# Absolute sums of the ternary weights by ScalarE inside the first layer's scans, and no fence behind that layer

**Profile.** One profiled execution on the slowest core, in us unless ns is written; L12 is line 12 of the kernel. 1 busy time (PEld: TensorE's weight loads), 2 busy tenths in 40 slices (PEclk: granted clock), 3 DMA queues, 4 the chain that ended last, 5 costly groups with the idle time before them and its releaser, 6 DMA issues.

```text
span 2447.7 us, 31255 instructions; the slowest of 8 cores (2429.5 to 2447.7 us)
## 1 busy us (share of the span) xinstructions
PE 1970.9 (81%) x9235; PEld 852.1 (35%) x9235; DVE 1170.6 (48%) x1640; ACT 860.0 (35%) x1461; POOL 370.1 (15%) x398
## 2 busy tenths in 40 slices
PE   1666866885897851398899999987677899999999
PEld 0222323332343310143344444443223344444444
DVE  2487587768777625556631333444325431222211
ACT  2524533452453324555532432423223230303010
POOL 3475164235333200000000000000000000000000
PEclk8988988997998975699999999999889999999999
DMA  5677230230241168753321114940000751515151
GB/s 123 130 169 120 58 90 27 75 101 29 65 117 48 53 204 278 228 174 121 119 63 35 35 35 58 107 80 33 1 1 1 147 165 50 180 49 164 65 165 51
DMA packets 81121, 233.18 MB, mean 95 GB/s; under 512 B 8576, under 2 KB 8832, under 8 KB 80384
## 3 DMA queue, kind: packets, MB, share of 16 engines
q1 hardware_dynamic: 66704, 187.86, 24.1%
q0 software_dynamic: 14256, 43.32, 12.3%
HBM read 256.91 MB, written 34.34 MB: 119 GB/s over the span
## 4 chain that ended last, share of the span: by engine, by line
PE 60%; DVE 15%; issue 8%; ACT 8%; DMA 5%; POOL 2%; DVEq 1%; ACTq 0%; SPq 0%; POOLq 0%
PE pB_pk L1246 8%; PE pB_pk L1224 8%; PE pD_pk L1741 7%; PE pD_pk L1727 7%; PE pD_pk L1719 7%; PE pA_pk L941 5%; PE pC_pk L1503 4%; DMA pB_ws<-B_W 4%; DVE pA_cv L640 3%; PE pA_pk L785 3%; PE pC_pk L1532 3%; PE pC_pk L1576 2%; ACT ln_xq L92 2%; POOL pA_S L368 1%; DVE pA_M L692 1%
## 5 line engine op out<-in xcount | busy, mean ns | idle before, releaser
L941 PE MATMUL pA_pk<-ln_xn,pA_wi 128*128 128x512 bf16 x1120 | 274.2, 405 | 74.3 <-ACT pA_raw L455 26.4
L1246 PE MATMUL pB_pk<-pB_hb,pB_w 128*128 128x512 bf16 x1024 | 230.8, 386 | 15.4 <-DVE xr L1187 12.7
L1224 PE MATMUL pB_pk<-ln_xn,pB_w 128*128 128x512 bf16 x1024 | 229.4, 382 | 3.8 <-DVE pB_w L1074 3.8
L941 PEld LDWEIGHTS pA_pk<-ln_xn,pA_wi 128*128 128x128 bf16 x1120 | 112.6, 103 | 230.1 <-issue 120.2
L394 POOL TENSOR_TENSOR pA_el<-pA_hl,pA_el 64x512 bf16<-64x512 bf16 x128 | 164.3, 1284 | 136.4 <-PE pA_pk L825 103.4
L1681 ACT ACTIVATE pD_sg<-pD_pk 128x512 bf16<-128x512 f32 x96 | 57.0, 597 | 360.6 <-PE pD_pk L1719 357.7
L1697 DVE TENSOR_TENSOR pD_hb<-pD_sg,pD_pk 128x512 bf16<-128x512 bf16 x96 | 66.0, 688 | 244.7 <-PE pD_pk L1727 155.9
L1727 PE MATMUL pD_pk<-ln_xn,pD_ring 128*128 128x512 bf16 x768 | 181.4, 379 | 0.0
L1719 PE MATMUL pD_pk<-ln_xn,pD_ring 128*128 128x512 bf16 x768 | 181.4, 379 | 0.0
L1741 PE MATMUL pD_pk<-pD_hb,pD_wd 128*128 128x512 bf16 x768 | 166.4, 379 | 0.0
L1246 PEld LDWEIGHTS pB_pk<-pB_hb,pB_w 128*128 128x128 fp8e4 x1024 | 100.7, 99 | 144.2 <-issue 30.2
(11 more groups left out here) (188 smaller groups left out, 2677.6 us busy)
## 6 DMA issues: line engine op xcount, KB each, us to landing
pB_ws<-B_W SPq DMA_DIRECT2D x128, 512.0 KB, 4.8
pD_ring<-D_wgu_scr SPq DMA_DIRECT2D x96, 512.0 KB, 3.7
pA_wi<-A_wab_scr SPq DMA_DIRECT2D x105, 256.0 KB, 2.7
pA_wo<-A_wob_scr SPq DMA_DIRECT2D x32, 512.0 KB, 3.6
D_wgu_scr<-D_wgu POOLq DMA_DIRECT2D x6, 2048.0 KB, 86.3
pA_wi<-A_wA POOLq DMA_DIRECT2D x35, 256.0 KB, 5.5
A_wab_scr<-pA_wi SPq DMA_DIRECT2D x35, 256.0 KB, 2.7
xr<-x_in SPq DMA_DIRECT2D x4, 2048.0 KB, 38.9
```

What stands on the lines that cost most here:

```text
L941: mm = e.matmul(b.pI[n % 3][:], b.wi[u % NRI][:, k * 128:(k + 1) * 128], g.XN[i % 2][:, k * TN:(k + 1) * TN], start=(k == 0), stop=(k == K ...
L1224: mm = e.matmul(b.pU[(f % 2) * 2 + t][:], b_w8(b, b_place(0, fc), k), xn(g, i, k), start=(k == 0), stop=(k == KC - 1))
L1246: mm = e.matmul(b.pD[t][:], b_w8(b, b_place(1, fc), dm), b_h(b, t, f), start=(f == 0), stop=(f == 7))
```

**Starting point.**

| | us |
|---|---|
| median of 3 runs | 2464.68 (2450.51 to 2716.93) |
| the profiled execution's own time | 2449.2 |
| its span | 2447.7 |
| TensorE busy | 1970.9 (81%) |
| VectorE busy | 1170.6 (48%) |
| ScalarE busy | 860.0 (35%) |

**Reference program.**

```
x = x + mamba(layernorm(x))       # A: projections (4256 columns), conv of 4, scan over T, gate, w_out
x = x + ternary_ffn(layernorm(x)) # B: 1024 -> 4096 -> 1024
x = x + linear_attention(layernorm(x))   # C
x = x + int8_ffn(layernorm(x))           # D

def _ternary(w):
    scale = jnp.maximum(jnp.mean(jnp.abs(w)), 1e-08)
    w_t = jnp.clip(jnp.round(w / scale), -1.0, 1.0)
    return w + jax.lax.stop_gradient(w_t - w)
h = jnp.einsum('bsd,fd->bsf', x, _ternary(W1)) + b1
h = jax.nn.gelu(h, approximate=False)
out = jnp.einsum('bsf,df->bsd', h, _ternary(W2)) + b2
```

**Patch.** The absolute sums leave phase B. ScalarE now starts the load of a piece of 128 x 512 f32 (256 KB) from its own queue and sums one piece behind the exponential of each head group, in all 16 scans: 128 pieces, two buffers. VectorE adds the sums up and makes the thresholds at the end of phase A. The layernorm of B's first tile goes into the projections of A's last tile, that of its second tile into the last output projections. The fence is replaced by waits on the last users of A's buffers that B's overlay. The output projection's weights come in halves (256 KB) in three buffers instead of wholes in two.

```diff
+def a_a_piece(e, g, m):
+    wi, r = divmod(m, NPIECE // 2)
+    e.dma_start(g.b.ws[m % 2][:], g.dB.W[wi][r // 2][:, r % 2 * 512:(r % 2 + 1) * 512]
+                ).then_inc(*g.wpc[m % 2].up(m))
+def a_a_abs(e, g, m):
+    b, ACT = g.b, g.ACT
+    e.wait_ge(*g.wpc[m % 2].at(m))
+    if m:
+        e.wait_ge(*ACT.at("A", "abs", m - 1))
+    e.activation(b.cv[0][:], b.ws[m % 2][:], AF.Abs, accum_out=g.acc[:, m:m + 1]).then_inc(*ACT.up("A", "abs", m))
+    if m + 2 < NPIECE:
+        e.wait_ge(*ACT.at("A", "abs", m))
+        a_a_piece(e, g, m + 2)
 ...
         e.activation(b.Eb[m % 2], b.pE[m % 2][:], AF.Exp).then_inc(*ACT.up("A", "E", i, q, m))
+        a_a_abs(e, g, n * NG + m)
 ...
@@ a_act @@
-            if i + 1 < NT and c < 4:
-                ln_a_cast(e, g, "A", i + 1, 2 * c)
-                ln_a_cast(e, g, "A", i + 1, 2 * c + 1)
+            if c < 4:
+                ln_a_cast(e, g, *LN_ORDER[i + 1], 2 * c)
+                ln_a_cast(e, g, *LN_ORDER[i + 1], 2 * c + 1)
 ...
+    for c in range(KC):
+        ln_a_cast(e, g, "B", 1, c)
+    ln_a_root(e, g, "B", 1)
 ...
@@ a_dve @@
-    for dm in range(KC):
-        a_v_out(e, g, NT - 1, dm, (b.pW, b.peL)[dm % 2])
+    b_v_parts(e, g)
+    a_v_out(e, g, NT - 1, 0, b.pE[0])
+    b_v_thr(e, g)
+    for dm in range(1, KC):
+        if dm == 5:
+            ln_v_var(e, g, "B", 1)
+        a_v_out(e, g, NT - 1, dm, b.pE[dm % 2])
+        for c in range(4 * (dm - 6), 4 * (dm - 5)) if dm >= 6 else ():
+            ln_v_xn(e, g, "B", 1, c, ("A", "in", NT - 1, NGI - 1))
 ...
+def b_entry(e, g):
+    e.wait_ge(*g.PE.at("A", "y", NT - 1, NCH - 1, 3))
+    e.wait_ge(*g.ACT.at("A", "Sb", NT - 1, NCH - 1, 1))
+    e.wait_ge(*g.DVE.at("A", "y", NT - 1, NCH - 1, 3))
+    e.wait_ge(*g.POOL.at("A", "decay", NT - 1, NCH - 1))
 ...
@@ b_sp @@
     for n in range(NSLAB):
+        wi, fc = b_order(n)
         if n >= 4:
-            e.wait_ge(*(g.ACT if n % 2 else DVE).at("B", "abs", n - 4))
-        e.dma_start(b.ws[n % 4][:], d.W[n // NFB][n % NFB]).then_inc(*g.wsd[n % 4].up("abs", n))
 ...
```

More of the change, by code:

```diff
@@ L161, in ln_buffers @@
     g.ksum = sb("ksum", [128, KC], F32)
+    g.acc = sb("acc", [128, NPIECE], F32)
+    g.tot = sb("tot", [128, 2], F32)
+    g.tre = sb("tre", [128, 2], F32)
+    g.tob = sb("tob", [128, 6], BF16)
+    g.thr = sb("thr", [128, 2], F32)
 NCH = 4
@@ L182, in sb @@
         return st.enter_context(nc.sbuf_tensor("pA_" + name, shape, dt))
-    b.h = [sb(f"h{i}", [128, 16 * TN], BF16) for i in range(2)]
+    b.h = [sb(f"h{i}", [128, 16 * TN], BF16) for i in (1, 0)][::-1]
     b.sg = sb("sg", [128, 16 * TN], BF16)
@@ L187, in a_buffers @@
     b.wi = [sb(f"wi{i}", [128, KC * 128], BF16) for i in range(NRI)]
-    b.wo = [sb(f"wo{i}", [128, 16 * 128], BF16) for i in range(2)]
+    b.wo = [sb(f"wo{i}", [128, KC * 128], BF16) for i in range(3)]
     b.E = [sb(f"E{i}", [128, TN], F32) for i in range(2)]
@@ L204, in a_buffers @@
     b.CC = sb("CC", [128, TN], BF16)
-    b.srms = sb("srms", [128, TN], F32)
+    b.ws = [sb(f"ws{i}", [128, 512], F32) for i in range(2)]
     b.tev = sb("tev", [128, 32], F32)
@@ L212, in a_buffers @@
     b.one = sb("one", [128, 128], F32)
-    b.zero = sb("zero", [128, 1], F32)
+    small = sb("small", [128, 4], F32)
+    b.zero, b.negA, b.dtb, b.eps6 = (small[:, n:n + 1] for n in range(4))
     b.caus = sb("caus", [128, 256], BF16)
@@ L218, in a_buffers @@
     b.snsc = sb("snsc", [128, 8], F32)
-    b.negA = sb("negA", [128, 1], F32)
-    b.dtb = sb("dtb", [128, 1], F32)
-    b.eps6 = sb("eps6", [128, 1], F32)
     return b
@@ L310, in a_sp_wo @@
 def a_sp_wo(e, g, i):
-    for dm in range(KC):
-        u = i * KC + dm
+    for half in range(2 * KC):
+        u = i * 2 * KC + half
         if u == 0:
             e.wait_ge(*g.cast_b.at("all"))
-        if u >= 2:
-            e.wait_ge(*g.PE.at("A", "wo", *divmod(u - 2, KC)))
-        e.dma_start(g.b.wo[u % 2][:], g.dA.wob[dm]).then_inc(*g.wod[u % 2].up(u))
+        if u >= 3:
+            e.wait_ge(*g.PE.at("A", "woh", u - 3))
+        e.dma_start(g.b.wo[u % 3][:], g.dA.wob[half // 2][:, half % 2 * 1024:(half % 2 + 1) * 1024]
+                    ).then_inc(*g.wod[u % 3].up(u))
 def a_const(e, g):
@@ L418, in a_a_root @@
     if j:
-        e.wait_ge(*ACT.at("ln", "s", j - 1))
+        e.wait_ge(*DVE.at("ln", "xn", j - 1))
     e.activation(g.msq[:], g.pS1[:], AF.Square, scale=1.0 / D).then_inc(*ACT.up("ln", "msq", j))
@@ L430, in a_a_root @@
     e.wait_ge(*ACT.now())
-    e.activation(b.srms[:], g.msq[:], AF.Exp, scale=-0.5).then_inc(*ACT.up("ln", "s", j))
+    e.activation(g.msq[:], g.msq[:], AF.Exp, scale=-0.5).then_inc(*ACT.up("ln", "s", j))
 def a_act(e, g):
@@ L440, in a_act @@
     a_a_root(e, g, 0)
+    a_a_piece(e, g, 0)
+    a_a_piece(e, g, 1)
     for i in range(NT):
@@ L469, in a_act @@
                 a_a_dec(e, g, i)
-            if i + 1 < NT and c < 4:
-                ln_a_cast(e, g, "A", i + 1, 2 * c)
-                ln_a_cast(e, g, "A", i + 1, 2 * c + 1)
-            if i + 1 < NT and c == 5:
+            if c < 4:
+                ln_a_cast(e, g, *LN_ORDER[i + 1], 2 * c)
+                ln_a_cast(e, g, *LN_ORDER[i + 1], 2 * c + 1)
+            if c == 5 and i + 1 < NT:
                 a_a_root(e, g, i + 1)
+            elif c == 5:
+                e.wait_ge(*POOL.at("A", "res", i, KC - 1))
+                ln_a_root(e, g, "B", 0)
         for q in range(NCH):
             a_a_scan(e, g, i, q)
+    for c in range(KC):
+        ln_a_cast(e, g, "B", 1, c)
+    ln_a_root(e, g, "B", 1)
 def a_a_dt(e, g, i):
@@ L566, in a_v_norm @@
         e.wait_ge(*DVE.now())
-        e.tensor_tensor(b.srms[:], b.srms[:], g.rstd[:], ALU.mult).then_inc(*DVE.up())
+        e.tensor_tensor(g.msq[:], g.msq[:], g.rstd[:], ALU.mult).then_inc(*DVE.up())
         if i:
@@ L575, in a_v_norm @@
     e.wait_ge(*DVE.now())
-    e.scalar_tensor_tensor(g.XN[i % 2][:, c * TN:(c + 1) * TN], t[:], b.snsc[:, c:c + 1], b.srms[:], ALU.mult,
+    e.scalar_tensor_tensor(g.XN[i % 2][:, c * TN:(c + 1) * TN], t[:], b.snsc[:, c:c + 1], g.msq[:], ALU.mult,
                            ALU.mult).then_inc(*DVE.up("xn", "A", i, c))
@@ L764, in a_dve @@
                 a_v_stats(e, g, i + 1)
+            elif c == 5:
+                ln_v_var(e, g, "B", 0)
             a_v_conv(e, g, i, c)
@@ L767, in a_dve @@
                 a_v_norm(e, g, i + 1, c - 6)
+            elif 6 <= c < 14:
+                ln_v_xn(e, g, "B", 0, c - 6, ("A", "in", 2, NGI - 1))
         if i == 0:
@@ L771, in a_dve, with a_e_wo @@
             a_v_scan(e, g, i, q)
-    for dm in range(KC):
-        a_v_out(e, g, NT - 1, dm, (b.pW, b.peL)[dm % 2])
-def a_e_wo(e, g, i, dm, part, parts, bank):
-    b = g.b
[L781 to L788, removed]
+    b_v_parts(e, g)
[7 more added lines that the diff above has]
+            ln_v_xn(e, g, "B", 1, c, ("A", "in", NT - 1, NGI - 1))
+def a_e_wo(e, g, i, dm, half, bank):
+    b = g.b
+    u = (i * KC + dm) * 2 + half
+    e.wait_ge(*g.wod[u % 3].at(u))
+    for f in range(8):
+        mm = e.matmul(bank[:], b.wo[u % 3][:, f * 128:(f + 1) * 128],
+                      b.h[i % 2][:, (half * 8 + f) * TN:(half * 8 + f + 1) * TN],
+                      start=(half == 0 and f == 0), stop=(half == 1 and f == 7))
+    mm.then_inc(*g.PE.up("A", "woh", u))
+    if half:
+        g.PE.mark("A", "wo", i, dm)
 def a_e_scan(e, g, i, q):
@@ L872, in fill @@
                     e.wait_ge(*DVE.at("A", "y", i - 1, NCH - 1, 3))
-                if dm == 0 and i + 1 < NT:
-                    e.wait_ge(*DVE.at("ln", "xn", LN_ORDER.index(("A", i + 1))))
-            a_e_wo(e, g, i - 1, dm, part % 2, 2, b.pW)
+                if dm == 0:
+                    e.wait_ge(*DVE.at("ln", "xn", i + 1))
+            a_e_wo(e, g, i - 1, dm, part % 2, b.pW)
     if n:
@@ L881, in a_e_scan @@
         e.wait_ge(*ACT.at("A", "C", i))
-        if i + 1 < NT:
-            e.wait_ge(*DVE.at("ln", "u", LN_ORDER.index(("A", i + 1))))
+        e.wait_ge(*(DVE.at("ln", "u", i + 1) if i + 1 < NT else DVE.at("ln", "var", i + 1)))
     e.transpose(b.pM[:, 128:192], b.dtv[0:64, sl], g.sid[0:64, 0:64])
@@ L943, in a_pe @@
             mm.then_inc(*PE.up("A", "in", i, n))
-            if i + 1 < NT and kind == "h" and 1 <= c <= 4:
+            if kind == "h" and 1 <= c <= 4:
                 if c == 1 and i:
                     e.wait_ge(*DVE.at("A", "out", i - 2, KC - 1) if i >= 2 else DVE.at("A", "S", i - 1, NCH - 1, 1))
-                ln_p_sum(e, g, "A", i + 1, 2 * c - 2)
-                ln_p_sum(e, g, "A", i + 1, 2 * c - 1)
+                ln_p_sum(e, g, *LN_ORDER[i + 1], 2 * c - 2)
+                ln_p_sum(e, g, *LN_ORDER[i + 1], 2 * c - 1)
         for q in range(NCH):
@@ L955, in a_pe @@
             e.wait_ge(*DVE.at("A", "y", NT - 1, NCH - 1, 3))
+        a_e_wo(e, g, NT - 1, dm, 0, b.pE[dm % 2])
+        a_e_wo(e, g, NT - 1, dm, 1, b.pE[dm % 2])
+        if dm == 0:
+            b_e_total(e, g)
```

(59 more changed lines are left out.)

**After the run.** Change in run time: -1.7%.

The changed kernel takes 2419.2 us (median) against 2457.0 before: 0.9834 of it, interval 0.9802 to 0.9866, a gain of 41 us or 1.7% (0.0166 x 2457.0). Forecast were 2375 us. Ratios and intervals compare undisturbed executions alone (this kernel's took 2411.0, 2412.3 and 2419.2 us), while a median is over all executions of a kernel unless single times are given. The profiled execution spans 2410.7 us (2447.7 before).

The account below looks back on a forecast made before the run. Phase A's scans were taken as bound by the to and fro of TensorE, VectorE and ScalarE, the abs pass by DMA. 129 - 15 - 7 - 38 = 69, plus about 5, gives 74 us off 2449: 2375 us, 8 in 10 within 2345 to 2412.

Parts of the forecast that it names:

- about 129 us leave the path: End of phase A to B's first up-projection: the abs pass, 887.34 to 1016.44 us, comes off the path, 129 us.
- 7 stay behind the last output projection: Behind the last output projection: end of the second tile's layernorm and the first ternary slab remain, about 7 us.
- the pieces cost 38 us, 2.4 in each of 16 scans: In phase A's scans: ScalarE's piece work mostly falls into idle time, but costs 2.4 us a scan, 38 for 16.
- each piece stands ahead of the next exponential: In each scan: a piece, 1.1 us of ScalarE, can delay the next exponential, which VectorE's mask waits for.
- the other side: Scans: all pieces' 1.1 us on the chain, or ScalarE waiting for late pieces; 2483 us; slower by over 2%: 0.03.
- the layernorm of B's first tile costs 15 us in tile 3's projections: In the projections of A's last tile: B's first layernorm, moved there, comes back on the path with 15 us.
- B's first matmuls no longer start at the halved clock: At the start of phase B: matmuls no longer begin at the halved clock, a gain of about 5 us.

**Why the prediction was wrong: the direction held, the gain was half of the forecast.**

The forecast was 2375 us, with 2345 to 2412 around it and a chance of 0.83 for faster by over 2%; the time came out at 2419 us, faster by 1.7%, which had a chance of 0.14. The main cause of the measured outcome: phase B's own pass over all weights for the absolute sums, bound by DMA with TensorE nearly idle, is off the path (on core 5, 121 us less from the last scan's start to the first up-projection), and about 87 us are paid for it elsewhere. The pieces (the 128 loads of 256 KB that ScalarE starts and sums within the scans) are the larger payer: without them the kernel takes 2354.1 us, 60 us less. Of these, 38 us are one wait in the first scan, for a piece that a large cast by DMA held back. The layernorm of B's first tile is the other payer: without it the kernel takes 26 us less.

- **That about 129 us leave the path, and 7 stay behind the last output projection.** Right in the difference: 122 were expected, 121.0 measured. Both ends were short by some 5 us, which cancelled, and that is luck. From the last output projection's end to the first up-projection it took 133.8 us before and 11.4 after (core 5), where the forecast had 129 and 7. The fence is only about 6 us of the gain (70 to 73 us instead of 64 to 66 with it put back), so it is the moved sums and layernorms that brought it.
- **That the pieces cost 38 us, 2.4 in each of 16 scans, as they stand ahead of exponentials.** This step failed, in kind and in size; that one scan alone also cost 38 us is chance. The pieces cost 60 us. The larger part lies in the first scan, 64.2 us instead of 25.8: a piece started at 185.41 us landed at 224.8, as a cast of 8 MB started at 176.57 had 81.3% of the DMA engines' time until it ended, and ScalarE waited for the piece 36 us with everything behind it. With that cast started in eight parts a tile later, and no other edit, the first scan took 27.3 us and the kernel 2380.4. The forecast had pieces that land late only as a way to the other side, and laid no price for it in the likeliest case. The cast was in the code right ahead of the scans, the DMA busy share before was 1.03 and 0.95 in the first two scans (core 0), and five weight loads of 256 KB, started just before, took 50.2 to 52.8 us to land (core 5).
- **That each piece stands ahead of the next exponential.** The mechanism was right; the size was too high. With the loads kept and only the sums and their waits left out, the kernel with the later cast went from 2380.4 to 2354 us: 26 us, 1.6 for each of 16 scans instead of 2.4, and only 0.7 in each of the 11 later scans that a scan follows. The issue of a load took ScalarE's queue 0.34 us, not the 0.46 taken from SyncE's, and neither the issues nor 27 us of short waits for landings cost anything measurable there.
- **That the layernorm of B's first tile costs 15 us in tile 3's projections.** The mechanism was right; the term was mis-sized, and given without a reading. The stretch from tile 2's last scan to tile 3's first grew by 32.3 us on core 5, 27 of them also with no pieces at all, and the kernel without this layernorm was 26 us faster. The forecast set a tile with a layernorm (110 us) against one without (71) and put most of the difference down to A's heavier second norm and GpSimd's part. Between the same events (a tile's last scan to the next tile's first) the two take 130.3 and 86.7 us on core 0 before, 44 apart, and more than half of that is what this layernorm costs. It is not VectorE's own work alone: with the 11.5 us of normalising left out, only 13 us came back, and VectorE still waited 19.2 us for silus of ScalarE (3.7 without any of the layernorm).
- **That B's first matmuls no longer start at the halved clock, and gain 5 us.** Failed, small: from the first up-projection to the end it took 1431.5 us before and 1432.8 after. TensorE was idle for 11.42 us ahead of it, and the granted clock of the first 10 us was 0.75 after and 0.73 before (core 5).
- **The sum.** 129 - 7 - 38 - 15 + 5 = 74 was forecast; with the measured terms 121 - 60 - 26 = 35, against 41 measured by the ratio and 34 in the traces. It was taken from 2449 us, the profiled execution, where the median before is 2457: that made the forecast 8 us lower.

Why the large cast holds a small load back for so long was not isolated. It is not a matter of ScalarE's queue: SyncE's three loads of 256 KB in those 45 us had a median of 30.4 us to landing. The trace gives this much: the cast moved 4.19 MB in 144 packets, 29 KB each and 9 per engine, so that one took an engine some 4 us (81.3% of 45 us over 9). ScalarE's queue moved 33.56 MB in 18,432 packets over the whole run, 144 for each piece, 9 per engine. If an engine takes one packet of each queue in turn, a piece waits for 9 of the cast's, by estimate 9 x 4 = 36 us, near the 39 us seen. The Trainium skill states such a rule (DMA: Bandwidth & Descriptors, "Queues, rings and completion order": each engine goes round the queues that have work, packet by packet). The count above agrees with it if a packet in the trace's count is one in that rule, which no run here shows. The cast in eight parts agrees too: each part had 32 packets of 16 KB (4.19 MB in 256), 2 per engine and some 1.9 us each, and the weight loads beside it had a median of 6.4 us to landing instead of 30.4. No run varied the size of the packets alone.

**What to carry to other kernels.**

Before loads are put on an engine that works in order, look at what the DMA engines carry at that place and at how long loads of that size already take there, not only at how idle the engine is: a long copy that cost nothing, because nobody waited for a load, becomes the longest wait of the kernel once somebody does. Here moving and splitting that copy was worth 32 us, nearly as much as the whole change. And when work leaves a DMA-bound stage for one bound by chains between engines, price it by a stage that already carries the same work, and take no part of that price off without a reading: the layernorm forecast at 15 us cost 26. Idle time does not make such work free: each 0.8 us of ScalarE ahead of an exponential cost the kernel 0.2 us (26 us over 128 pieces) although ScalarE was busy for only 34 of 93 us.

**What the runs showed of the hardware that was not expected.**

- A load of 256 KB that lands in a median of 2.9 us took 39 us beside one software DMA of 8 MB that had been issued 9 us earlier, with only one other piece, started 1.9 us later, on its queue.
- The same load's issue occupied ScalarE's queue for 0.34 us, and 0.49 us passed until its next instruction began (225.68 to 226.17); the read of the accumulator took 0.19 us.
- While ScalarE waited (190 to 224 us) TensorE worked for 1.60 of 34 us, and its granted clock was 0.52, near the lower of its two levels. Over the whole first scan it was 0.58, against 0.70 in the first scan before on the same core; TensorE's busy time in it grew only from 17.6 to 19.0 us, so little of the 38 us is the clock.
